# The exchange of v on ScalarE's own DMA queue, a new order in front of relu and exp, and two factor pairs among the last tiles

## The diff under test

The two DMAs of `swap_v` leave SyncE's stream and are issued by ScalarE behind the move of k. In ScalarE's step the high part of x (`split_x`) and the spread of the v pairs (`spread_v`) stand ahead of relu and exp. Pairs 0 and 1 of W1 are split and multiplied inside the last tile steps; so that banks 0 to 3 are free for them, the last two tiles' y and the last tile's o go to other banks. `split_factors` and `add_pair` themselves are the same.

```diff
+        LAST = TILES - 1
+        def y_bank(n):
+            return {LAST - 1: bank[4], LAST: bank[6]}.get(n, b_y)[:, 0:DIM]
+        def o_bank(n):
+            return (bank[5] if n == LAST else b_o)[:, 0:DIM]
 ...
 # SyncE
-            def swap_v(n, p):
-                sp.wait_ge(v_used, n + 1)
-                for half in range(2):
-                    to, rows = (slice(h * HALF, (h + 1) * HALF) for h in (1 - half, half))
-                    sp.dma_start(v_parts[to, p, 1, :], v_parts[rows, p, 2 * half, :]).then_inc(v_swapped, 16)
             def step(t):
-                if has(t, 0):
-                    swap_v(t, t % 2)
 ...
 # ScalarE
+            def swap_v(n, p):
+                act.wait_ge(v_used, n + 1)
+                for half in range(2):
+                    to, rows = (slice(h * HALF, (h + 1) * HALF) for h in (1 - half, half))
+                    act.dma_start(v_parts[to, p, 1, :], v_parts[rows, p, 2 * half, :]).then_inc(v_swapped, 16)
 ...
             def step(t):
-                if has(t, 2):
-                    features(t + 2)
                 if has(t, 4):
                     split_x(t + 4, (t + 4) % XRING, loads_of(t + 4))
                 if has(t, -1):
                     spread_v(t - 1, (t - 1) % 2)
+                if has(t, 2):
+                    features(t + 2)
                 if has(t, 0):
                     move_q(t)
                     move_v(t, t % 2)
                     move_k(t)
+                    swap_v(t, t % 2)
 ...
-            tile_steps(step)
+            tile_steps(step, last=LAST - 1)
+            act.wait_ge(factor_w_ready, 1)
+            split_factors(0, 0, 0)
+            step(LAST)
+            split_factors(0, 0, 1)
+            tile_steps(step, first=LAST + 1)
 ...
-            for s in range(SLOTS):
+            for s in range(2, SLOTS):
                 split_factors(0, 0, s)
 ...
 # VectorE
             def step(t):
                 if has(t, 0):
                     carry(t)
                 if has(t, -1):
                     mask_scores(t - 1)
+                if t == LAST:
+                    split_factors(0, 0, 0)
 ...
                 if has(t, -3):
                     layer_norm1(t - 3)
+                if t == LAST:
+                    split_factors(0, 0, 1)
 ...
 # TensorE
                 if has(t, -2):
+                    if t > LAST:
+                        pe.wait_ge(scores_masked, TILES)
                     output_projection(t - 2)
 ...
-            tile_steps(step, first=-2)
+            tile_steps(step, first=-2, last=LAST)
+            pe.wait_ge(qk_used, TILES)
+            pe.wait_ge(y_used, LAST - 1)
+            pe.wait_ge(o_used, LAST)
+            add_pair(0, 0, 0, True)
+            step(LAST + 1)
+            add_pair(0, 0, 1, False)
+            step(LAST + 2)
 ...
-            pe.wait_ge(qk_used, TILES)
-            pe.wait_ge(o_used, TILES)
-            for s in range(SLOTS):
-                if s == 0:
-                    pe.wait_ge(y_used, TILES)
-                add_pair(0, 0, s, s == 0)
+            for s in range(2, SLOTS):
+                add_pair(0, 0, s, False)
```

More of the change, by code:

```diff
@@ L460, in move_o @@
                     act.wait_ge(y_ready, n)
-                o = b_o[:, 0:DIM].rearrange("p (k n) -> p k n", k=KT)
+                o = o_bank(n).rearrange("p (k n) -> p k n", k=KT)
                 copy(oT_high, o, ACT.Copy).then_inc(o_high, 1)
@@ L470, in move_y @@
                     act.wait_ge(y_added, n)
-                copy(y_sb[:], b_y[:, 0:DIM], ACT.Copy).then_inc(y_used, 1)
+                copy(y_sb[:], y_bank(n), ACT.Copy).then_inc(y_used, 1)
             def move_q(n):
@@ L520, in _ @@
             act.wait_ge(zeroed, 3)
-            tile_steps(step)
-            def move_x1T(g):
-                if starts_late(g):
-                    act.wait_ge(x1T_landed, 256 * g)
-                for k in range(KT):
-                    if not starts_late(g):
-                        act.wait_ge(x1T_psum, k + 1)
-                    src = x1T[:, k] if starts_late(g) else bank[k].rearrange("p (j n) -> p j n", j=GROUP)
-                    copy(x1T_hl[:, 0, k, :].rearrange("p (j n) -> p j n", j=GROUP), src, ACT.Copy).then_inc(x1T_high, 1)
             def split_factors(fc, n, s):
@@ L542, in split_factors, with move_x1T @@
                     copy(factor_hl[:, 0, s % SPLITS, part], slot[:, s, part], ACT.Copy).then_inc(factor_high, 1)
+            tile_steps(step, last=LAST - 1)
             act.wait_ge(factor_w_ready, 1)
-            for s in range(SLOTS):
+            split_factors(0, 0, 0)
+            step(LAST)
+            split_factors(0, 0, 1)
+            tile_steps(step, first=LAST + 1)
+            def move_x1T(g):
+                if starts_late(g):
+                    act.wait_ge(x1T_landed, 256 * g)
+                for k in range(KT):
+                    if not starts_late(g):
+                        act.wait_ge(x1T_psum, k + 1)
+                    src = x1T[:, k] if starts_late(g) else bank[k].rearrange("p (j n) -> p j n", j=GROUP)
+                    copy(x1T_hl[:, 0, k, :].rearrange("p (j n) -> p j n", j=GROUP), src, ACT.Copy).then_inc(x1T_high, 1)
+            for s in range(2, SLOTS):
                 split_factors(0, 0, s)
@@ L712, in normalise_q, with split_factors @@
                                                op0=ALU.min, op1=ALU.mult).then_inc(qnorm_ready, 1)
+            def split_factors(fc, n, s):
+                pair = fc * PAIRS + n * SLOTS + s
+                high, low = factor_hl[:, 0, s % SPLITS], factor_hl[:, 1, s % SPLITS]
+                dve.wait_ge(s_slot[s], 32 * (fc * ROUNDS + n + 1))
+                dve.wait_ge(factor_high, 3 * pair + 1)
+                nc.vector.scalar_tensor_tensor(out=low[:, 0:DIM], in0=slot[:, s, 0:DIM],
+                                               scalar=factor_w[:, fc, bass.ds(n * SLOTS + s, 1)],
+                                               in1=high[:, 0:DIM].bitcast(F32), op0=ALU.mult, op1=ALU.subtract)
+                for i, part in enumerate(LARGE_HALVES):
+                    dve.wait_ge(factor_high, 3 * pair + 2 + i)
+                    last = nc.vector.tensor_tensor(low[:, part], slot[:, s, part], high[:, part].bitcast(F32), ALU.subtract)
+                last.then_inc(factor_low, 1)
             def step(t):
@@ L751, in _ @@
             tile_steps(step, first=-2)
[L754 to L766, removed]
             def normalise1(g):
@@ L789, in split_x1T @@
                     nc.vector.tensor_tensor(low, src, high.bitcast(F32), ALU.subtract).then_inc(x1T_low, 1)
-            for s in range(SLOTS):
+            for s in range(2, SLOTS):
                 split_factors(0, 0, s)
-                if s == SPLITS - 1:
+                if s == 2:
                     layer_norm1(TILES - 1)
@@ L905, in output_projection @@
                 for k in range(KT):
-                    last = split_product(b_y[:, 0:DIM], (oT_high[:, k, :], oT_low[:, k, :]),
+                    last = split_product(y_bank(t), (oT_high[:, k, :], oT_low[:, k, :]),
                                          (wout_hl[:, 0, k, :], wout_hl[:, 1, k, :]), first=(k == 0), last=(k == KT - 1))
@@ L952, in scores, with from_state @@
                 last.then_inc(scores_ready, 1)
-            def from_state(parity, first):
+            def from_state(o, parity, first):
                 halves = (1,) if first else (0, 1)
@@ L961, in from_state, with from_scores @@
                             column = k * P + half * HALF
-                            mm(b_o[rows, column:column + HALF], state_sb[rows, parity, half, k, :],
+                            mm(o[rows, column:column + HALF], state_sb[rows, parity, half, k, :],
                                qT[rows, parity, k, half * HALF:(half + 1) * HALF], start=(half == halves[0] and k == 0),
                                stop=False, skip_group_check=True)
-            def from_scores():
+            def from_scores(o):
                 for half in range(2):
@@ L971, in from_scores @@
                             column = k * P + half * HALF
-                            last = mm(b_o[r * PAIR:(r + 1) * PAIR, column:column + HALF], v_pairs[:, half, 4 * k + r, :],
+                            last = mm(o[r * PAIR:(r + 1) * PAIR, column:column + HALF], v_pairs[:, half, 4 * k + r, :],
                                       scores_sb[:, r, 2 * k + half, :], start=False, stop=True, skip_group_check=True)
@@ L1004, in step @@
                         pe.wait_ge(o_used, t - 1)
-                    from_state(1 - parity, t % TILES_PER_SEQ == 1)
+                    from_state(o_bank(t - 1), 1 - parity, t % TILES_PER_SEQ == 1)
                 if has(t, 0):
@@ L1018, in step @@
                     pe.wait_ge(scores_masked, t)
-                    from_scores()
+                    from_scores(o_bank(t - 1))
                 if has(t, 0):
```

## What the kernel has to compute

```python
# x: (8, 1024, 256), 16 heads of 16
q, k, v = split(x @ w_qkv, 3)
q, k = rope(q), rope(k)
q, k = elu(q * SCALE) + 1, elu(k * SCALE) + 1
for t in sequence:                       # causal linear attention
    kv += outer(k_t, v_t); ks += k_t
    out_t = (q_t @ kv) / max(q_t . ks, 1e-6)
x = layernorm(x + out @ w_out)
# FFN whose weights are composed: the best 32 of 64 primitives by logit
W = sum_k softmax(top_k(logits))_k * A[idx_k] @ B[idx_k]      # W1 and W2
x = layernorm(x + gelu(x @ W1) @ W2)
```

## Baseline

| | |
|---|---|
| median of 3 runs | 933.59 us (931.65 to 934.64) |
| the profiled execution: its own time, its span | 934.93 us, 933.1 us |
| PE matmul busy | 872.6 us (94%) |
| DVE, ACT, POOL busy | 685.8, 560.1, 346.6 us |
| mean granted TensorE clock | 0.995 |

### One profiled run, no edit

How to read it: one execution, slowest core, us unless ns; L and a number is a source line. 1 busy time by engine, 2 the same in 40 slices (tenths; PEclk the granted TensorE clock), 3 DMA queues, 4 the chain that set the end, 5 groups by cost and what they waited for, 6 DMA issues and landing times.

```text
span 933.1 us, 35193 instructions
## 1 busy us (share of the span) xinstructions
PE 872.6 (94%) x14144; PEld 748.2 (80%) x14144; DVE 685.8 (73%) x1520; ACT 560.1 (60%) x1294; POOL 346.6 (37%) x408
## 2 busy tenths in 40 slices
PE   3899999999998999999699999999999999999996
PEld 2688888888887888888577997888888888888885
DVE  5688888888887887878465766777777777777764
ACT  3678787878787887878545554444444444444441
POOL 3577777777777777776340000000000000000000
PEclk9999999999999999999999999999999999999999
DMA  5422212222222222121079861322222222222221
GB/s 174 104 71 55 71 54 72 55 68 58 64 62 60 66 60 65 54 64 28 20 203 232 212 166 45 87 72 67 67 67 67 67 67 67 67 67 69 70 49 38
DMA packets 110951, 74.14 MB, mean 79 GB/s; under 512 B 71012, under 2 KB 104420, under 8 KB 110820
## 3 DMA queue, kind: packets, MB, share of 16 engines
q1 hardware_dynamic: 110820, 72.24, 29.2%
HBM read 39.18 MB, written 8.39 MB: 51 GB/s over the span
## 4 chain that ended last, share of the span: by engine, by line
issue 60%; POOL 15%; ACT 15%; PE 7%; DVE 1%; DMA 1%; POOLq 0%; SPq 0%; ACTq 0%; DVEq 0%
POOL scratch L344 7%; POOL qT L364 4%; ACT v_pairs L435 4%; ACT scratch L450 4%; POOL w_hl L355 3%; PE psum L873 3%; ACT qT_heads L481 3%; ACT w_hl L416 2%; PE psum L950 1%; ACT qT_heads L480 1%; PE psum L972 1%; PE psum L928 1%; PE psum L915 1%; DMA slot<-w_qkv 1%; PE psum L922 0%
## 5 line engine op out<-in xcount | busy, mean ns | idle before, releaser
L873 PE MATMUL psum<-wqkv_hl,w_hl 128*128 128x512 f32 (+1 forms) x1536 | 347.8, 375 | 13.2 <-DVE wqkv_hl L608 9.4
L873 PEld LDWEIGHTS psum<-wqkv_hl,w_hl 128*128 128x128 f32 x1536 | 263.7, 191 | 60.4 <-issue 10.9
L1124 PE MATMUL psum<-w_hl,split_store 128*128 128x512 f32 x512 | 181.7, 399 | 0.1
L406 POOL TENSOR_TENSOR rstd<-var,exponent 128x4 f32<-128x4 f32 x16 | 16.1, 1007 | 432.7 <-DVE var L679 432.7
L575 ACT ACTIVATE split_store<-psum 128x512 fp32r<-128x512 f32 x128 | 76.9, 601 | 138.3 <-PE psum L873 138.3
L1126 PE MATMUL psum<-w_hl,split_store 128*128 128x256 f32 x512 | 143.8, 281 | 0.0
L838 DVE TENSOR_TENSOR split_store<-scratch,split_store 128x512 fp32r<-128x512 f32 x128 | 85.9, 685 | 45.2 <-ACT scratch L579 45.0
L1124 PEld LDWEIGHTS psum<-w_hl,split_store 128*128 128x128 f32 x512 | 96.2, 188 | 24.3 <-DVE split_store L838 0.4
L690 DVE TENSOR_TENSOR scores_sb<-psum,const_sb 128x1024 f32<-128x1024 f32 x64 | 78.4, 1224 | 31.1 <-PE psum L950 31.1
L1063 PE MATMUL psum<-split_store 128*128 128x256 f32 (+1 forms) x576 | 93.9, 324 | 5.0 <-DVE split_store L765 5.0
L1126 PEld LDWEIGHTS psum<-w_hl,split_store 128*128 128x128 f32 x512 | 96.7, 189 | 0.7
(11 more groups left out here) (100 smaller groups left out, 1435.3 us busy)
## 6 DMA issues: line engine op xcount, KB each, us to landing
slot<-factors SPq DMA_DIRECT2D x64, 320.0 KB, 4.3
xT_in<-xT SPq DMA_DIRECT2D x64, 128.0 KB, 3.1
stream<-x SPq DMA_DIRECT2D x64, 128.0 KB, 3.0
v_parts<-v_parts SPq DMA_DIRECT2D x128, 64.0 KB, 2.0
scratch<-stream SPq DMA_DIRECT2D x16, 512.0 KB, 3.0
out<-stream SPq DMA_DIRECT2D x16, 512.0 KB, 2.9
v_parts<-feat SPq DMA_DIRECT2D x240, 32.0 KB, 1.9
slot<-w_qkv SPq DMA_DIRECT2D x2, 384.0 KB, 4.0
```

Source lines behind the costliest of these rows:

```text
L873: product = mm(to, left[a], right[b], start=start and first and i == 0, stop=(last and i == 2) or not start, skip_group_check=not start)
L1124: mm(to.rearrange("p (a n) -> p a n", a=2), high, w2_hl[:, :, f, :], start=(f == 0), stop=True, skip_group_check=True)
```

## On the chip

Change in run time: +3.3%.

The changed kernel takes 964.89 us (median of 4 runs, 962.32 to 967.9), beside 934.12 us (4 runs) for the kernel before: a ratio of 1.0328, 95% interval 1.0282 to 1.0374. It is slower by 3.3%, outside the range predicted, 913 to 934 us. The profiled execution took 967.9 us, its span 966.1 us, its mean granted clock 0.981.

What follows compares the result with a forecast made beforehand. Tiles were taken as bound by the relu-to-rope-sum loop beside a nearly full TensorE, which would become the bound. 933.6 - 8 (TensorE's wait) - 4 (end) = 921.6 us, range 913 to 934 us.

Steps and rivals of the forecast that it cites:

- What bounds the tiles: In the tiles: loop from ScalarE's relu through its moves to GpSimd's rope sum, nearly as long as TensorE's 6.3 us step.
- TensorE's 11.8 us of waiting for the move of v: In 400 us of tiles, TensorE's wait for ScalarE's move of v; most expected back, about 8 us.
- The hold: ScalarE issuing two DMAs in each step: about 1.06 us, of which about 0.3 us runs under the move of k.
- the loop gets shorter by a few tenths and TensorE becomes the bound: In the tiles: spread of v, 0.83 us, and split of x fill ScalarE's 1.11 us idle before relu, leaving the loop.
- strongest way to slower: In the tiles: relu waits for spread and landing; with ScalarE held, about 0.2 us a step longer, 942 us; slower 0.14.
- The 8.7 us of issue stay: In 400 us of tiles, the 8.7 us TensorE lost to issue would remain unchanged.
- The end: After the last projection: pairs 0 and 1 done among the last tiles let pair 2's split start sooner, saving 4 us.

## Looking back

### Why the prediction was wrong

The prediction was 921.6 us, faster; the kernel took 964.89 us.

**The main cause.** Moving the exchange of v to ScalarE and the spread of v in front of relu put two things into the loop that times the tiles, from relu through ScalarE's moves to GpSimd's rope sum and back. One is ScalarE's hold: its compute stands idle 0.84 us in each step while it issues the two DMAs, and the split of k behind them, GpSimd's rope sum and the next relu are late by that. The other is the flight of the exchange, which must land before the spread and so before relu. With ScalarE issuing the exchange and relu left first, as before the change, the kernel took 991.5 us (ratio 1.0574) and its spread waited for no landing: the hold alone, in every step. With the split of x and the spread in front of relu and SyncE issuing, it took 948.4 us (1.0096): the flight alone. Both together are the changed kernel, 1.0328. The new order thus costs 1.1% where SyncE issues (1.0096, against 0.9982 with relu first) and saves 2.5% where ScalarE does: there it takes the spread's 0.83 us and the split out of the stretch that the hold had lengthened. The granted clock is not the main cause: in the tiles it was 0.98 in the changed kernel, and 1.00 in the slowest of all, the one with the hold alone.

**What bounds the tiles: right for the kernel before.** The prediction named the loop through relu and rope sum, usually 6.65 us a step, beside a TensorE with 6.3 us of work. With the split of x alone in front of relu and SyncE issuing, TensorE's 11.8 us of waiting for the move of v went to 1.1 us, its shortest steps took 6.3 us, and the kernel took 931.0 us.

**The hold: nearly right in size.** The prediction took 1.06 us of issue a step with 0.3 us under the move of k, so some 0.76 us; the traces show 0.84 us. What it costs depends on the order: with relu first a step took 7.60 us in place of 6.65 us, and with the spread in front of relu the steps with an early landing took 6.43 us, where 6.1 us was enough with SyncE issuing. The Trainium skill ("Perfetto Trace Analysis", section "DMA Instruction — HWDGE (DVE, Sync)") says that the profiled window of such a DMA is the issuing sequencer's, which is free for its next instruction only at the end, and that the movement of the data is not in it. The trace agrees: two DMAs took 1.12 us on ScalarE's queue, and its next instruction started just behind them. The Trainium skill ("DMA: Bandwidth & Descriptors", section "Issuing engines are not separate DMA queues") calls this time usually small relative to the DMA itself; here 1.12 us stand beside a landing 2.5 us after the first issue.

**The step that failed: "the loop gets shorter by a few tenths and TensorE becomes the bound".** It left the landing out of that loop. Steps in which the exchange landed early did get shorter, 6.43 us for 6.65 us. But about every other step it landed late, and those took about 7.4 to 8 us. The prediction had the flight as its strongest way to slower and priced flight and hold at 0.2 us a step, 942 us in all; they measured 0.5 us a step. It worked from the range of the landings before the change, 1.9 to 3.6 us after each DMA's own issue, and did not ask how often they are late. In the trace of the kernel before, 34 of the 64 exchanges landed more than 3 us after their first issue, the other 30 after 2.5 to 2.9 us. So the change did not make the landings late; it made the kernel wait for them. Before it, from 40 to 440 us, nothing waited, because relu and exp, 1.2 us, ran between the landing and the spread. With the wait for the landing alone taken away from the changed kernel (the exchange goes to a buffer that nobody reads, and the exchanged half of v is left out) the ratio fell from 1.0328 to 1.0114.

**"The 8.7 us of issue stay": wrong where it would have mattered.** TensorE's largest such row measured 10.4 us in the changed kernel, but 14.4 us with the split of x alone in front of relu and SyncE issuing, and 22.6 us without the landing's wait: the two kernels in which TensorE waited least for other engines show the most of this time.

**The end: mis-sized.** 4 us were counted for the two pairs of factors among the last tiles; alone they changed the time by 0.2%, with no change inside the interval, and the traces show about 1.5 us. Their products, 3.0 us each, stand in front of the last two tiles' projections and delay the last one by some 3.6 us.

**What stays open.** Of the 1.1% that remain without the landing's wait, the parts of the hold, of TensorE's issue stalls and of its clock (0.97 in the tiles in place of 1.00) were not told apart. That instruction packets make the landings late is a coincidence seen in the traces and was not tried.

### What to carry to other kernels

A DMA that moves to a computing engine's queue is not free for that engine: here two of them held ScalarE's compute for 0.84 us in each step, in front of whatever stood behind them. Look for who waits for that engine's next instruction. Before an operation is moved ahead, list what it waits for, and ask whether the time it used to stand behind was what hid that wait; take the late landings and how often they come, not the median, where a landing enters a loop. Changes bundled together can differ in sign: here the split of x in front of relu, with SyncE issuing and the two pairs, made the kernel 0.6% faster (930.97 us, ratio 0.9939), while the whole bundle made it slower by 3.3%.

### What the runs showed of the hardware

One 16 KB instruction packet took about 1.4 us of one DMA engine, and a 128 KB exchange under way with it landed 3.6 us after its first issue in place of 2.5 us. The Trainium skill ("DMA: Bandwidth & Descriptors", section "Why a DMA increments its semaphore by 16 and not by 1") says that each of up to 16 engines posts its own share of the increment after its own data, so the full count waits for the last engine; the late landings beside a single long packet agree with that. Whether the exchange shared its queue with the x loads or had one of its own, and whether the loads were held back or not, early and late landings alternated, in the kernel before the change too; with the spread in front of relu and a wait for the landing, the short and long steps alternated with them.
